# Scores of two units in one run: the order of TensorE's work in a 64-wide causal attention

## The chip, the cores and the metric

The kernel runs on one core of a Trainium2 chip. Its metric is the device time of one execution in microseconds (us). Five engines work side by side, each through a queue of its own and in the order of that queue: TensorE (PE, and PEld for its weight loads), VectorE (DVE), ScalarE (ACT), GpSimd (POOL) and SyncE (SP). They meet through semaphores: an instruction may raise one when it is done, and a wait in a queue holds up all that is behind it in that queue.

## The reference, cut to what matters

The program computes two transformer layers on 4 sequences of 512 tokens of width 256. The first layer is a linear attention and a gated network, the second begins with a 16-wide attention. Its last part holds the attention that the change touches, which is followed by a mixture of experts:

```python
h = _rms(x, ln_w)
q = (h @ wq).reshape(B, S, NHEADS, HEAD_DIM)      # B, S = 4, 512; 32 heads of 64
k = (h @ wk).reshape(B, S, KVHEADS, HEAD_DIM)     # 8 heads
v = (h @ wv).reshape(B, S, KVHEADS, HEAD_DIM)
q, k = _rope(q, k)
scores = jnp.einsum('bqhd,bkhd->bhqk', q, k) / np.float32(np.sqrt(HEAD_DIM))
scores = jnp.where(causal[None, None], scores, jnp.float32(-1e+30))
attn = jax.nn.softmax(scores, -1)
o = jnp.einsum('bhqk,bkhd->bqhd', attn, v).reshape(B, S, NHEADS * HEAD_DIM)
x = x + o @ wo
```

## The kernel before

The wide attention runs in 32 rounds, one for each sequence and each group of four query heads with their key head (`ROUNDS = B * G64`). A round has 16 units. A unit is 128 queries of one head against all keys that they may see; four units of the same queries make a quad. The quads run from the last 128 queries to the first, so units 0 to 3 have 512 keys, 4 to 7 have 384, 8 to 11 have 256 and 12 to 15 have 128.

The order of work is written out by hand in a list of 16 slots, `WIDE`. Slot a begins with the scores of unit a; behind them stands side work, partly of this round (0), partly of the next (1) or of the one before (-1):

```python
9: [("turn_qk", 1, 2), ("turn", 0, 2), ("high", 1, 2), ("qkv", 1, 3)],
10: [("low", 1, 2), ("turn_qk", 1, 3), ("turn", 0, 3)],
11: [("turn", 0, 4), ("high", 1, 3)],
12: [("low", 1, 3), ("turn", 0, 5), ("values", 0, 0), ("values", 0, 1), ("turn_qk", 1, 4), ("values", 0, 2),
     ("values", 0, 3)],
13: [("turn", 0, 6), ("turn_qk", 1, 5)],
14: [("turn_qk", 1, 6), ("project", 0, 0)],
15: [("turn_qk", 1, 7), ("values", 0, 4), ("values", 0, 5), ("values", 0, 6), ("turn", 0, 7)]
```

All engines go through the same list, and each does its own part of an entry, in that order:

- `scores`: TensorE makes two matmuls into one of two banks of PSUM (line 1804), the even units into bank 0, the odd ones into bank 1. VectorE masks the scores, takes their maximum and copies them out (line 1061, with a short read of the accumulator behind it). ScalarE makes the exponentials and their sum (line 1437). Two slots later VectorE inverts the sum (line 1033) and GpSimd scales the row (line 674). As there are two banks, the scores of unit a wait until the maximum of unit a-2 has been read, which is the semaphore `max` at a count of a-1.
- `turn`: TensorE transposes 128 keys of four units (line 1814), steps 0 to 9 in a round; the bank is emptied by VectorE for even steps (line 1068) and by ScalarE for odd ones (line 1450).
- `values`: probabilities times values (line 1826); the last step of a quad is copied out by ScalarE (line 1463).
- `project`: the output projection (line 1835), added to the residual by VectorE (line 1042).
- `qkv`: the projection of 128 tokens of the next round (line 1844). VectorE turns it by the rope (lines 1019 to 1026), GpSimd adds the two halves (line 685).
- `high` and `low`: ScalarE rounds the rotated rows to the matmul's type (line 1467), VectorE makes the rest (line 1081, the low parts).
- `turn_qk`: TensorE transposes these rows (line 1856), tiles 0 to 7 of a round, all through one bank, which ScalarE empties (line 1429) before the next tile may start.

So on VectorE an entry of a slot comes ahead of the maximum of the next slot's unit, whenever the scores of that unit are there. The first round lacks the entries of a round before it, the last one those of a round behind it. `pe_work` issues TensorE's part, and `wide` calls it for each round.

Of the kernel before, what the change touches and what calls it, by code (L numbers as in the profile page):

```python
# [74 lines left out]
def two_layers(nc, x_in, slope, W_qkvu, W_out0, SU_ug, SU_dp, Wscale_ug, Wscale_dp, W_up, W_gate, W_down,  # L75
               Wq1, Wk1, Wv1, Wo1, ln_w, ff_ln_w, wq, wk, wv, wo, wg, w1, w3, w2, consts, out):
    ctx = ExitStack()
    with ctx:
# [7 lines left out]
        bank = [banks[i // 2][:, 512 * (i % 2):512 * (i % 2) + 512] for i in range(8)]  # L86
# [153 lines left out]
        def operands(name, n):  # L240

            return second.enter_context(nc.sbuf_tensor(name, [P, n], F32R))[:]
# [37 lines left out]
        wide_q = operands("wide_q", 2 * R64 * S).rearrange("p (u h n) -> p u h n", u=2, h=R64)  # L280
        wide_k = operands("wide_k", 4 * S).rearrange("p (u h n) -> p u h n", u=2, h=2)
# [138 lines left out]
        def reached(n):  # L420

            return not isinstance(n, int) or n > 0
# [1159 lines left out]
        def _(pe):  # L1582
# [153 lines left out]
            for b in range(B):  # L1736
                pe.wait_ge(f0["x_lo"], 2 * b + 2)
                w, x_h, x_l = wug_hi, x_hi[b % 2], x_lo[b % 2]
                for k in range(IC):
                    n = b * IC + k  # L1740
                    if n >= 2:
                        pe.wait_ge(f0["glu"], n - 1)
                    for j in range(2):
                        at = bank[2 + 2 * (k % 2) + j] if n >= 2 else empty(2 + 2 * (k % 2) + j)
                        lows = wug_lo[2 * j + k // 4]
                        for c in range(DC):
# [3 lines left out]
                            ins = nc.tensor.matmul(at, lows[:, c, P * (k % 4):P * (k % 4) + P], x_h[:, c, :], start=False,  # L1750
                                                   stop=(c == DC - 1))
                    ins.then_inc(f0["up"], 1)
                    lin_side(beside_ffn(b, k))
                for t in range(TB):
# [6 lines left out]
                    at = bank[6 + t // 2][:, D * (t % 2):D * (t % 2) + D]  # L1761
                    for k in range(IC):
# [5 lines left out]
                        ins = nc.tensor.matmul(at, a_lo[:, k, cols], wd_hi[:, k, :], start=False, stop=(k == IC - 1))  # L1768
# [18 lines left out]
            def pe_work(at, ops, it, par, n_y, w_qkv, w_out):  # L1787

                spare = 1 if ops is at.windows["steady"] else 0
                for kind, d, a in ops:  # L1790
                    n = it + d
                    n0 = n * len(at.steps)
                    side = (par + d) % 2
                    if kind == "scores":
                        q, i, sbank = a // 4, a % 4, bank[at.sbank(a)]
                        r, g = at.quads[q]
                        keys = P * at.keys(r)
                        qcols = slice(P * r, P * r + P)
                        if i == 0 and q == 0:
                            pe.wait_ge(at.sem["m_sb"], n * at.turns + at.turns)  # L1800
                        if reached(n * at.units + a - 1):
                            pe.wait_ge(at.sem["max"], n * at.units + a - 1)
                        for w in range(2):
                            ins = nc.tensor.matmul(sbank[:, 0:keys], wide_q[:, side, i, qcols], wide_k[:, side, w, 0:keys],  # L1804
                                                   start=(w == 0), stop=(w == 1))
                        ins.then_inc(at.sem["s_ps"], 1)
                    elif kind == "turn":
                        q, k = at.steps[a]
                        pe.wait_ge(at.sem["norm"], n * at.units + 4 * q + 4)
                        evac = at.sem[("pt_dve", "pt_act")[a % 2]]  # L1810
                        if reached(n * (len(at.steps) // 2) + a // 2):
                            pe.wait_ge(evac, n * (len(at.steps) // 2) + a // 2)
                        for i in range(4):
                            ins = nc.tensor.transpose(bank[PTBANK[a % 2]][:, P * i:P * i + P],  # L1814
                                                      at.prob(4 * q + i)[:, P * k:P * k + P], ident)
                        ins.then_inc(at.sem["t_ps"], 1)
                    elif kind == "values":
                        q, k = at.steps[a]
                        r, g = at.quads[q]
                        pe.wait_ge(at.sem[("pt_dve", "pt_act")[a % 2]], n * (len(at.steps) // 2) + a // 2 + 1)  # L1820
                        if q % at.per_row == 0 and k == 0 and reached(n * TB + q // at.per_row):
                            pe.wait_ge(at.sem["o_sb"], n * TB + q // at.per_row)
                        flags = dict(start=(k == 0), stop=(k == at.keys(r) - 1))
                        pT = at.probsT[:, a, :]
                        for e in range(2):
                            ins = nc.tensor.matmul(bank[OBANK][HD64 * e:HD64 * e + HD64, 0:D], wide_v[:, side, k, :],  # L1826
                                                   pT.rearrange("p (c e n) -> p e c n", e=2, n=P)[:, e], **flags)
                        ins.then_inc(at.sem["pv"], 1)
                    elif kind == "project":
                        pe.wait_ge(at.sem["o_sb"], n * TB + a + 1)  # L1830
                        pe.wait_ge(at.sem["yb"], n_y - spare)
                        ring = at.onT.shape[1]
                        chunks = S // ring // P
                        for c in range(chunks):
                            ins = nc.tensor.matmul(at.ybank("project", a)[:, 0:D], at.onT[:, a % ring, P * c:P * c + P], w_out(n, c),  # L1835
                                                   start=(c == 0), stop=(c == chunks - 1))
                        ins.then_inc(at.sem["y_ps"], 1)
                        n_y = n_y + 1
                    elif kind == "qkv":
                        if reached(n_y):  # L1840
                            pe.wait_ge(at.sem["yb"], n_y - spare)
                        first = S * sequence_of(n) + P * wide_tile(a)
                        for c in range(DC):
                            ins = nc.tensor.matmul(at.ybank("qkv", a)[:, 0:QKV], wide_xT[:, c, first:first + P], w_qkv(n, c),  # L1844
                                                   start=(c == 0), stop=(c == DC - 1))
                        ins.then_inc(at.sem["qkv_ps"], 1)
                        n_y = n_y + 1
                    elif kind == "turn_qk":
                        t, i = a // at.pieces, a % at.pieces
                        if i == 0:  # L1850
                            pe.wait_ge(at.sem["qk"], n * TB + t + 1)
                        if reached(n * at.turns + a):
                            pe.wait_ge(at.sem["m_sb"], n * at.turns + a)
                        src, z, heads = wide_x, P * (R64 if i else 0), (2 if i else R64)
                        for h in range(heads):
                            ins = nc.tensor.transpose(bank[MBANK][:, P * h:P * h + P].bitcast(F32R),  # L1856
                                                      src[:, t % 2, z + P * h:z + P * h + P], ident_r[:])
                        ins.then_inc(at.sem["m_ps"], 1)
# [117 lines left out]
            for b in range(B):  # L1976
# [3 lines left out]
                for c in range(DC):  # L1980
                    for t in range(TB):
                        ins = nc.tensor.transpose(bank[2 * (b % 2) + c][:, P * t:P * t + P],
                                                  hn[:, TB * b + t, P * c:P * c + P], ident)
# [5 lines left out]
            for n, matrix in ((5, later), (6, ones)):  # L1989
                ins = nc.tensor.matmul(bank[n][:, 0:NT * E], matrix, above.rearrange("p t e -> p (t e)"), start=True, stop=True)  # L1990
            ins.then_inc(m5["rank"], 1)
            for t in range(NT):
# [3 lines left out]
                for k in range(TOPK):  # L1996
                    ins = nc.tensor.matmul(bank[7][:, 0:2 * TILES], row_hot[:, t % 4, k, :],
                                           weighed[:, t % 4, k].rearrange("p w j -> p (w j)"),
                                           start=(t == 0 and k == 0), stop=(t == NT - 1 and k == TOPK - 1))
# [14 lines left out]
            for j in range(TILES + 2):  # L2014
                if j < TILES:
# [7 lines left out]
                    for c in range(DC):  # L2023
                        ins = nc.tensor.matmul(bank[j % 2], m_xT[:, j % 2, c, :],  # L2024
                                               w13[:, bass.ds(e, 1), c, :, :].rearrange("p e i d -> p (e i d)"),
                                               start=(c == 0), stop=(c == DC - 1))
# [3 lines left out]
                if 1 <= j <= TILES:  # L2030
# [3 lines left out]
                    for c in range(DC):  # L2034
                        ins = nc.tensor.transpose(bank[4 + (j - 1) % 2][:, P * c:P * c + P], m_a[:, (j - 1) % 2, P * c:P * c + P], ident)
                    ins.then_inc(m5["aT_ps"], 1)
                if j >= 2:
# [3 lines left out]
                    for c in range(DC):  # L2041
                        ins = nc.tensor.matmul(bank[6 + j % 2][:, 0:D], m_aT[:, j % 2, c, :],
                                               w2s[:, bass.ds(experts[j - 2], 1), c, :].rearrange("p e d -> p (e d)"),
                                               start=(c == 0), stop=(c == DC - 1))
# [56 lines left out]
```

## Time and profile before

| | us |
|---|---|
| median of 3 runs | 2030.41 |
| lowest, highest | 2022.88, 2030.51 |
| the profiled execution | 2029.75 |
| its span, first to last instruction | 2027.9 |

The sums go by the profiled execution. TensorE's busy time covers 88% of the span. The wide attention lies between about 784 and 1650 us from the start of the span. Matmuls are recorded from their issue to a modelled end, so that neighbours overlap in the records; the start of the next group tells better than the end how long one holds the engine. Of several instructions in one row, the time is that from the start of the first to the end of the last.

### The profile page before, as it was taken

The numbers are of one execution on the slowest core, as the hardware profiler recorded it, in microseconds if no ns is written. First come the engines' busy times: TensorE is split into PE (matmuls) and PEld (weight loads), VectorE is DVE, ScalarE is ACT, GpSimd is POOL, SyncE is SP. The second block draws the span as 40 slices with busy tenths as digits, with TensorE's granted clock in tenths as the row PEclk, the third lists the DMA queues.
The fourth block names the chain that finished last, engine by engine and source line by source line (L and its number), as shares of the span: only waits on it lengthen the run. The fifth ranks groups of instructions, "written<-read, shape, count | busy, mean of one in ns | idle before, by whom it ended". The sixth has DMA issues, their size and how long they took to land.

```text
span 2027.9 us, 32170 instructions
## 1 busy us (share of the span) xinstructions
PE 1781.9 (88%) x10598; PEld 1204.7 (59%) x10598; DVE 1292.6 (64%) x3898; ACT 1059.4 (52%) x2853; POOL 901.7 (44%) x1012
## 2 busy tenths in 40 slices
PE   4998899968898846999999999999999975799994
PEld 2665678843333324777777777777777755555552
DVE  5775544437888865877777777777778766422222
ACT  3333343325666624666666666666666651344442
POOL 3993000003331003555555555555555551588884
PEclk8998889978999967999999999999999985899997
DMA  5000020000010010000000000000000009255556
GB/s 158 1 1 1 1 63 1 1 0 1 1 42 1 1 44 0 1 1 1 1 1 1 1 1 1 1 1 1 1 1 1 1 3 332 45 83 83 83 83 167
DMA packets 61425, 61.69 MB, mean 30 GB/s; under 512 B 13136, under 2 KB 58320, under 8 KB 61264
## 3 DMA queue, kind: packets, MB, share of 16 engines
q0 software_dynamic: 15360, 20.98, 6.6%
q1 hardware_dynamic: 45904, 38.65, 5.9%
q8 instruction: 90, 1.47, 0.3%
q14 instruction: 71, 0.58, 0.1%
HBM read 40.48 MB, written 19.14 MB: 29 GB/s over the span
## 4 chain that ended last, share of the span: by engine, by line
PE 64%; DVE 15%; ACT 8%; issue 7%; POOL 4%; DMA 2%; SPq 0%; POOLq 0%; DVEq 0%; ACTq 0%
PE banks L1844 8%; PE banks L1804 7%; PE banks L1835 6%; PE banks L1826 5%; PE banks L1814 4%; PE banks L1944 3%; PE banks L1648 3%; PE banks L2024 3%; PE banks L1856 2%; POOL wdT L742 2%; DVE con L1109 2%; PE banks L1710 2%; PE banks L1873 2%; POOL y_rows L756 2%; PE banks L1931 1%
## 5 line engine op out<-in xcount | busy, mean ns | idle before, releaser
L1804 PE MATMUL banks<-wide_k,wide_q 128*128 128x512 f32 (+3 forms) x1024 | 308.9, 384 | 4.7 <-DVE con L1061 1.9
L1437 ACT ACTIVATE wugT<-wugT,con 128x512 f32<-128x512 f32 (+1 forms) x256 | 170.4, 667 | 126.7 <-DVE con L1061 126.7
L674 POOL TENSOR_TENSOR wugT<-wugT,con 128x512 f32<-128x512 f32 (+1 forms) x256 | 232.8, 935 | 2.4 <-DVE con L1033 2.2
L1061 DVE CUSTOM_DVE_ANT_0 wugT<-banks,wide_mask 128x512 f32<-128x512 f32 (+1 forms) x256 | 158.3, 618 | 94.3 <-PE banks L1804 87.9
L685 POOL TENSOR_TENSOR attn<-attn 128x320 f32<-128x320 f32 x128 | 111.3, 870 | 236.4 <-DVE attn L1021 236.4
L1804 PEld LDWEIGHTS banks<-wide_k,wide_q 128*128 128x128 f32 x1024 | 167.4, 190 | 71.4 <-issue 24.8
L1844 PE MATMUL banks<-late,attn 128*128 128x384 f32 x512 | 190.4, 495 | 2.0 <-DVE attn L1026 1.2
L1109 DVE TENSOR_REDUCE con<-banks 128x1 f32<-128x512 f32 x256 | 163.5, 680 | 34.2 <-PE banks L1886 34.0
L1826 PE MATMUL banks<-attn 128*64 128x256 f32 x1280 | 173.2, 392 | 0.0
L1268 DVE TENSOR_TENSOR late<-late,banks 128x256 f32<-128x256 f32 x80 | 33.7, 421 | 196.2 <-ACT late L1570 172.6
L2024 PE MATMUL banks<-w,late 128*128 x320 | 156.2, 611 | 2.4 <-ACT late L1560 1.7
L1081 DVE TENSOR_TENSOR wide_x<-attn,wide_x 128x256 fp32r<-128x256 f32 (+1 forms) x256 | 144.0, 601 | 19.6 <-ACT wide_x L1467 19.6
L756 POOL DMA_INDIRECT y_rows<-xnT,scatter_at x80 | 127.0, 1587 | 34.3 <-issue 22.0
L1814 PE MATMUL banks<-con,wugT 128*128 128x128 f32 x896 | 138.6, 277 | 0.1
L1835 PE MATMUL banks<-late,attn 128*128 128x256 f32 x512 | 137.1, 390 | 0.7 <-ACT attn L1463 0.7
L1856 PE MATMUL banks<-ident_r,wide_x 128*128 128x128 f32 x768 | 110.7, 254 | 25.7 <-ACT wide_k L1429 12.7
L674 POOL TENSOR_TENSOR attn<-attn,con 128x128 f32<-128x128 f32 x128 | 49.7, 399 | 175.2 <-DVE con L1033 175.2
L1450 ACT ACTIVATE attn<-banks 128x512 f32<-128x512 f32 x160 | 94.2, 589 | 49.8 <-PE banks L1814 49.7
L1482 ACT ACTIVATE wugT<-banks 128x512 f32<-128x512 f32 x172 | 93.6, 599 | 47.4 <-PE banks L1873 45.6
L1856 PEld LDWEIGHTS banks<-ident_r,wide_x 128*128 128x128 f32 x768 | 84.8, 141 | 56.4 <-issue 28.1
L1844 PEld LDWEIGHTS banks<-late,attn 128*128 128x128 f32 x512 | 92.9, 193 | 40.7 <-issue 1.8
L1068 DVE COPY attn<-banks 128x512 f32<-128x512 f32 x160 | 109.3, 683 | 7.1 <-PE banks L1814 7.1
(308 smaller groups left out, 4098.6 us busy)
## 6 DMA issues: line engine op xcount, KB each, us to landing
w<-in_L_ffn_w_dram SPq DMA_DIRECT2D x32, 256.0 KB, 5.6
late<-in_L_ffn_w_dram SPq DMA_DIRECT2D x16, 256.0 KB, 6.2
y_rows<-wqkv1T SPq DMA_DIRECT2D x1, 2176.0 KB, 7.9
x<-in_L_attn_x_dram SPq DMA_DIRECT2D x4, 512.0 KB, 9.1
late<-in_L_ffn_wq_dram SPq DMA_DIRECT2D x2, 1024.0 KB, 7.5
late<-in_L_ffn_wo_dram SPq DMA_DIRECT2D x1, 2048.0 KB, 8.6
h_rows<-wugT SPq DMA_DIRECT2D x1, 2048.0 KB, 8.6
y_rows<-x SPq DMA_DIRECT2D x1, 2048.0 KB, 12.7
```

The lines of the kernel that those rows point to most:

```text
L674: nc.gpsimd.tensor_tensor(p, p, rinv[:, m:m + 1].to_broadcast([P, n]), ALU.mult).then_inc(at.sem["norm"], 1)
L756: nc.gpsimd.indirect_dma_start(y_rows[j % 2], bass.IndirectOffsetOnAxis(ap=scatter_at[:, j:j + 1], axis=0), m_y[:, j % 4, :], None, comput ...
L1061: nc.vector.tensor_tensor_reduce(at.prob(a)[:, 0:kk], sc, wide_mask[:, S - kk:S], -1.0, 3.0e38, ALU.add, ALU.min, negmax[:, a:a + 1]).then ...
L1109: nc.vector.tensor_reduce(n_max[:, s % 4, j // 4, j % 4, e:e + 1], bank[3 + (2 * pair + e) % 3], AX, ALU.max, negate=True).then_inc(n1["ma ...
L1437: nc.scalar.activation(at.prob(m)[:, 0:n], at.prob(m)[:, 0:n], ACT.Exp, bias=negmax[:, m:m + 1], scale=-1.0, accum_out=rowsum[:, m:m + 1]) ...
L1804: ins = nc.tensor.matmul(sbank[:, 0:keys], wide_q[:, side, i, qcols], wide_k[:, side, w, 0:keys], start=(w == 0), stop=(w == 1))
L1814: ins = nc.tensor.transpose(bank[PTBANK[a % 2]][:, P * i:P * i + P], at.prob(4 * q + i)[:, P * k:P * k + P], ident)
L1826: ins = nc.tensor.matmul(bank[OBANK][HD64 * e:HD64 * e + HD64, 0:D], wide_v[:, side, k, :], pT.rearrange("p (c e n) -> p e c n", e=2, n=P) ...
L1835: ins = nc.tensor.matmul(at.ybank("project", a)[:, 0:D], at.onT[:, a % ring, P * c:P * c + P], w_out(n, c), start=(c == 0), stop=(c == chu ...
L1844: ins = nc.tensor.matmul(at.ybank("qkv", a)[:, 0:QKV], wide_xT[:, c, first:first + P], w_qkv(n, c), start=(c == 0), stop=(c == DC - 1))
L1856: ins = nc.tensor.transpose(bank[MBANK][:, P * h:P * h + P].bitcast(F32R), src[:, t % 2, z + P * h:z + P * h + P], ident_r[:])
L2024: ins = nc.tensor.matmul(bank[j % 2], m_xT[:, j % 2, c, :], w13[:, bass.ds(e, 1), c, :, :].rearrange("p e i d -> p (e i d)"), start=(c == ...
```

## The change

For the scores alone, the loop in `pe_work` acts on every second slot. In an even slot a TensorE issues the scores of unit a and then those of unit a+1, each with its own wait for `max` and its own semaphore. Then comes the side work of slot a. In the odd slot that follows there are no scores left, and its side work comes directly behind. The lists of the other engines stay as they are.

```diff
-                    if kind == "scores":
-                        q, i, sbank = a // 4, a % 4, bank[at.sbank(a)]
+                    if kind == "scores" and a % 2 == 0:
+                        q = a // 4
                         r, g = at.quads[q]
                         keys = P * at.keys(r)
                         qcols = slice(P * r, P * r + P)
-                        if i == 0 and q == 0:
+                        if a == 0:
                             pe.wait_ge(at.sem["m_sb"], n * at.turns + at.turns)
-                        if reached(n * at.units + a - 1):
-                            pe.wait_ge(at.sem["max"], n * at.units + a - 1)
-                        for w in range(2):
-                            ins = nc.tensor.matmul(sbank[:, 0:keys], wide_q[:, side, i, qcols], wide_k[:, side, w, 0:keys],
-                                                   start=(w == 0), stop=(w == 1))
-                        ins.then_inc(at.sem["s_ps"], 1)
+                        for unit in (a, a + 1):
+                            if reached(n * at.units + unit - 1):
+                                pe.wait_ge(at.sem["max"], n * at.units + unit - 1)
+                            for w in range(2):
+                                ins = nc.tensor.matmul(bank[at.sbank(unit)][:, 0:keys], wide_q[:, side, unit % 4, qcols],
+                                                       wide_k[:, side, w, 0:keys], start=(w == 0), stop=(w == 1))
+                            ins.then_inc(at.sem["s_ps"], 1)
                     elif kind == "turn":
```

## Rows read from the trace of the kernel before

**Rows 1.** The page: busy us (share, instructions) of each engine; granted clock in 40 slices.

```profile
PE 1781.9 (88%) x10598; PEld 1204.7 (59%) x10598; DVE 1292.6 (64%) x3898; ACT 1059.4 (52%) x2853; POOL 901.7 (44%) x1012
PEclk8998889978999967999999999999999985899997
```

**Rows 2.** TensorE's timeline, one round: start us, us, engine, line, operation, count [idle before].

```profile
1003.70 0.71 PE L1804 MATMUL banks<-wide_k,wide_q 128*128 128x512 f32 x2
...
1013.41 0.62 PE L1804 MATMUL banks<-wide_k,wide_q 128*128 128x384 f32 x2
...
1014.62 1.13 PE L1835 MATMUL banks<-late,attn 128*128 128x256 f32 x4
...
1019.14 1.46 PE L1844 MATMUL banks<-late,attn 128*128 128x384 f32 x4
...
1022.17 0.44 PE L1804 MATMUL banks<-wide_k,wide_q 128*128 128x128 f32 x2
1022.45 0.62 PE L1814 MATMUL banks<-con,wugT 128*128 128x128 f32 x4
1023.00 1.08 PE L1826 MATMUL banks<-attn 128*64 128x256 f32 x8
...
1025.49 0.44 PE L1804 MATMUL banks<-wide_k,wide_q 128*128 128x128 f32 x2
1025.77 0.62 PE L1814 MATMUL banks<-con,wugT 128*128 128x128 f32 x4
1026.38 0.36 PE L1856 MATMUL banks<-ident_r,wide_x 128*128 128x128 f32 x2
1026.58 0.41 PE L1804 MATMUL banks<-wide_k,wide_q 128*128 128x128 f32 x2
1027.40 0.51 PE L1856 MATMUL banks<-ident_r,wide_x 128*128 128x128 f32 x4 [0.41 <-ACT wide_k L1429]
1027.75 1.10 PE L1835 MATMUL banks<-late,attn 128*128 128x256 f32 x4
1028.49 0.53 PE L1804 MATMUL banks<-wide_k,wide_q 128*128 128x128 f32 x2
1028.85 0.34 PE L1856 MATMUL banks<-ident_r,wide_x 128*128 128x128 f32 x2
...
1030.97 0.71 PE L1804 MATMUL banks<-wide_k,wide_q 128*128 128x512 f32 x2
```

**Rows 3.** Timeline of VectorE in the same round.

```profile
1013.48 0.07 DVE L1061 DVE_READ_ACCUMULATOR2_ANT con<- 128x1 f32 x1
...
1020.63 0.49 DVE L1019 TENSOR_TENSOR attn<-banks,con 128x320 f32<-128x320 f32 x1 [0.42 <-PE banks L1844]
...
1021.71 0.40 DVE L1061 CUSTOM_DVE_ANT_0 wdT<-banks,wide_mask 128x256 f32<-128x256 f32 x1
1022.03 0.08 DVE L1061 DVE_READ_ACCUMULATOR2_ANT con<- 128x1 f32 x1
1022.03 1.40 DVE L1081 TENSOR_TENSOR wide_x<-attn,wide_x 128x256 fp32r<-128x256 f32 x2
...
1023.43 0.40 DVE L1061 CUSTOM_DVE_ANT_0 wdT<-banks,wide_mask 128x256 f32<-128x256 f32 x1
...
1025.01 0.67 DVE L1081 TENSOR_TENSOR wide_x<-attn,wide_x 128x256 fp32r<-128x256 f32 x2 [0.31 <-ACT wide_x L1467]
```

**Rows 4.** Timeline of ScalarE in the same round.

```profile
1026.87 0.38 ACT L1429 ACTIVATE wide_k<-banks 128x256 fp32r<-128x256 f32 x1
```

**Rows 5.** Timeline of GpSimd in the same round.

```profile
1022.49 0.80 POOL L674 TENSOR_TENSOR wdT<-wdT,con 128x256 f32<-128x256 f32 x1
```

**Rows 6.** Timeline of TensorE in two earlier stages.

```profile
137.03 1.05 PE L1708 MATMUL banks<-con,early 128*128 128x1 f32 x8 [1.46 <-ACT even L1327]
...
321.96 0.50 PE L1748 MATMUL banks<-x_hi,wug_hi 128*128 128x512 f32 x1 [1.38 <-DVE glu L974]
```

**Rows 7.** A stretch: its us; PE, PEld, DVE, ACT, POOL busy; granted clock.

```profile
138.20:141.60 3.40, 3.40 (x9) 2.69 (x9) 3.36 (x5) 1.14 (x3) 3.32 (x3) 0.51 0.02 5
```

## The prediction

> **What bounds the kernel now.** I read the page first, for the share of each engine and for where the clock drops [rows 1], then one steady round of the wide stage on TensorE, instruction by instruction [rows 2], then VectorE, ScalarE and GpSimd beside it [rows 3 to 5]. The reader is to see three things.
>
> First, the period. Unit 0 of one round starts at 1003.70 us, unit 0 of the next at 1030.97: 27.27 us. The stage has 32 rounds, so some 872 of the 2027.9 us of the span are this pattern, nearly all at full clock. TensorE is recorded as busy nearly throughout; its gaps are small and each of them is a meeting with another engine.
>
> Second, the meetings. Unit 12 starts at 1022.17 although the transposes ahead of it were through before; it waits for VectorE's maximum of unit 10, whose read-out begins at 1022.03 [rows 2, 3]. So from the start of a read-out to the waiting scores it takes 0.14 us. The transposes of tile 6 of the next round (1027.40) stand still for 0.41 us, until ScalarE has emptied the bank of tile 5 (1026.87 to 1027.25) [rows 2, 4]. Tile 5 itself (1026.38) comes 0.61 us after the transposes of step 6.
>
> Third, how far VectorE is behind at that place. Its queue runs in the order of the list: after the QKV tile of slot 9 it does the rope of that tile (from 1020.63), the maximum of unit 10 (1021.71), the low parts of slot 10 (1022.03, 1.40 us), and only then the maximum of unit 11 (1023.43) [rows 3]. Today nobody waits for that last one: unit 13, which needs it, is issued at 1025.49, after all side work of slot 12.
>
> **What the change does to this.** It adds and removes no instruction, and no DMA; on VectorE, ScalarE and GpSimd nothing moves in the queue. On TensorE each odd unit moves ahead of the side work of the even slot before it, and so does its wait for the maximum of two units earlier. As the queue is in order, everything behind that wait stands too: the side work of both slots, and through it ScalarE and VectorE, which wait for its banks. So for each of the eight pairs (a, a+1) the question is whether the maximum of unit a-1 has been read when unit a is through.
>
> For seven pairs it has. The nearest of them is pair 6, 7: unit 6 starts at 1013.41 and holds TensorE some 0.4 us, and the maximum of unit 5 is read out at 1013.48, so unit 7 can start at 1013.62; cost between 0 and 0.2 us, taken as 0, because the next work is released by something later anyway: the project at 1014.62 waits for ScalarE's copy of the output, which comes after the exponential of unit 5 [rows 2, 3]. For the same reason I take the other shifts in slots 0 to 9 as nothing: unit 5 now runs ahead of the QKV tile of slot 4 (cost between 0 and 0.3 us a round), while the merged pairs save one return to the scores each (a gain between 0 and 0.1 us in that stretch); both end in the same meeting at 1014.62, whose chain starts on VectorE, which was not idle before it. I enter +0.02 for all of these.
>
> **Pair 12, 13.** Unit 12 still starts at 1022.17, and the next group starts 0.28 us later, at 1022.45 [rows 2]. Unit 13 is now next, and needs unit 11. Unit 10's maximum takes from 1021.71 to its read-out at 1022.03, 0.32 us; unit 11's, of the same size, starts at 1023.43, so it is read out from 1023.75 and unit 13 starts at 1023.75 + 0.14 = 1023.89 [rows 3]. This chain begins at the end of the QKV tile of slot 9 (1019.14 + 1.46 = 1020.60), which stands in the same place in both orders, so it does not move. TensorE idles 1023.89 - 1022.45 = 1.44 us, then runs unit 13 for 0.28, and the transposes of step 5, which started at 1022.45, start at 1024.17: **+1.72 us** on everything behind.
>
> The uncertain term is the low parts inside the chain. They took 1.40 us at 1022.03 with GpSimd at work beside them (1022.49 to 1023.29) and 0.67 us at 1025.01 [rows 3, 5]. What GpSimd does there follows the same rope in both orders, so I take 1.40; at 0.67 the stall would be 0.73 shorter. The Trainium skill, "SBUF — State Buffer", under "SBUF: two separate sides", says that a VectorE operation with two SBUF inputs and a GpSimd operation that reads SBUF exclude each other whole. By that rule the low parts could not have begun before 1023.29 and would end near 1023.96, and the stall would be some 0.5 us longer; the row of unit 11 has them done by 1023.43, so here the measurement decides.
>
> **What comes back after it.** Four credits in slots 12 to 15 [rows 2, 4]:
> - Unit 13 no longer stands between the values of slot 12 and the transposes of step 6: these take its place, 1025.77 - 1025.49 = -0.28.
> - Tile 5 was 0.61 us behind the start of step 6, of which four transposes and the turn to another kind take about 0.5 (the four transposes of step 5, at 1022.45, have the next group 0.55 behind them, at 1023.00, with no wait between). Its bank is now free in time, as ScalarE has had 1.4 us more: -0.11 (0 to -0.24).
> - Units 14 and 15 run where TensorE waited for tile 5 to be emptied; of 1.02 us between tile 5 and tile 6, ScalarE's eviction with its two hand-overs needs about 0.92 if it starts at once (first released 0.4 us after 1026.38, then 0.38, then 0.15): -0.10 (0 to -0.41, the whole idle time).
> - Unit 15 no longer stands between the project (1027.75) and tile 7: from 1028.49 to 1028.85 are 0.36, of which the start is recorded ahead of the project's last columns; taken as -0.20 (-0.11 to -0.36).
>
> Sum of a round: 1.72 + 0.02 - 0.28 - 0.11 - 0.10 - 0.20 = **+1.05 us**. It holds in the first round and the 30 steady ones; the last has no QKV tile of a next round, so no rope and no low parts ahead of unit 11, and is taken as unchanged. 31 x 1.05 = 32.6. The profiled execution took 2029.75 us (span 2027.9 and 1.85 around it), 0.66 below the median of the three runs; 2029.75 + 32.6 = 2062.4, and against the median 2030.41 + 32.6 = **2063 us**.
>
> **Bounds.** With the low parts at 0.67 the round gains 0.73: +0.32, in 31 rounds 10 us, 2040; with all four credits at their far ends as well (1.29 instead of 0.69) it is -0.28, 9 us less than now, 2022. With only the first credit, and pair 6, 7 and unit 5 at their full 0.2 and 0.3: 1.72 - 0.28 + 0.5 = 1.94, 60 us, 2090. Not all of these go one way; the forecast's own range is 2047 to 2080.
>
> **Rivals.**
> (1) *Not slower: VectorE is not what unit 13 meets.* If the maximum of unit 11 were read before unit 12 is through, there would be no stall, and a round would keep what the merged runs save: unit 15's place (0.20), the wait at tile 5 (0.11) and some of the tile 6 wait (0.10), 0.4 us, in 31 rounds 12 us: 2018. The point from which it decides: unit 11 read out at 1022.31 instead of 1023.75, so 1.44 us earlier. For it: the scores of unit 11 are in their bank earlier than before. Against it: VectorE was not waiting for these scores at 1023.43, it came from the low parts without a pause, and those it can't pass [rows 3]. Break-even is 1.05 us earlier, which more than the fast low parts (0.73) would be needed for. 0.07.
> (2) *No change that can be told:* fast low parts, with the credits between middle and full: 2022 to 2040 (Bounds). Low parts at 0.67 were seen where GpSimd ran beside them for a shorter stretch; nothing in the change brings that about in slot 10. 0.05.
> (3) *Slower than forecast: the clock.* TensorE now idles about 1.4 us in each round. In this trace an idle of 1.38 us before 321.96 left the clock at 1.00, and after one of 1.46 us before 137.03 the granted clock was 0.51 from 138.2 to 141.6, the lower of its two levels (1.2 GHz) [rows 6, 7]. A fall like this costs half of its 3.4 us, 1.7 us, in a stage that TensorE bounds; in every round 31 x 1.7 = 53 on top, 2116, in a third of them 2081. For it: the new idle lies between the two. Against: the work around it is dense, and of the two the one that lost the clock is the longer. The Trainium skill, "TensorE: Matmul & The Clock Gate", Part 1, under "A second HAM failure mode: psum-queue depth-cycling", tells of a kernel whose short waits for PSUM banks between groups of matmuls let the clock swing between its levels; this is that pattern, and by that rule (3) would be the likeliest. The shorter waits of every round before the change, 0.41 us among them, have not done it here. 0.11.
>
> **How the numbers follow.** Forecast 0.77, rival (1) 0.07, (2) 0.05, (3) 0.11. The range 2043 to 2086 holds the forecast nearly whole and about half of (3); it leaves out (1), most of (2) and the full clock loss, below 2 in 10. A measurement of this kernel can tell about 0.5% (10 us) from no change: faster by more than that 0.05 (most of 1), within it 0.08 (rest of 1, most of 2, a little of the forecast's low end), slower 0.87.
>
> **What would show it.** In the profile of the changed kernel: a period of about 28.3 us between starts of unit 0; one idle gap of TensorE before the second 128-column scores of each round, released by VectorE's unit maximum (line 1061), 31 times; as unit 12's record lasts to 1022.17 + 0.44 = 1022.61, the gap is recorded as some 1.3 us, about 40 us in all; the rope after the fourth QKV tile some 16.9 us after unit 0, as now; the idle before tile 6 smaller than 0.41; clock 1.00 through the stage. The forecast is wrong in size if the low parts of slot 10 change their duration, wrong in kind if the longest wait of a round is before another line, or if the clock drops.

## The result, and the profile after

The changed kernel takes 2077.19 us (median of 4 runs, 2075.42 to 2081.72) against 2029.75 us of the kernel before (the median of 4 runs as well): a ratio of 1.0245, 95% interval 1.0216 to 1.0273. It is slower by about 47 us, where 33 were forecast. The profiled execution took 2075.77 us, its span is 2074.0.

The lines of the page that answer to [rows 1]; the last one is the group of the scores, whose line is now 1805 (all lines behind it move by one as well). Below it stands the same group on the page of before:

```profile
span 2074.0 us, 32170 instructions
PE 1798.0 (87%) x10598; PEld 1207.9 (58%) x10598; DVE 1284.1 (62%) x3898; ACT 1073.5 (52%) x2853; POOL 903.0 (44%) x1012
PEclk9999999959999968999999999999999995999997
L1805 PE MATMUL banks<-wide_k,wide_q 128*128 128x512 f32 (+3 forms) x1024 | 250.7, 362 | 45.6 <-DVE con L1061 42.5
```

```profile
L1804 PE MATMUL banks<-wide_k,wide_q 128*128 128x512 f32 (+3 forms) x1024 | 308.9, 384 | 4.7 <-DVE con L1061 1.9
```

The number of instructions is the same, and TensorE's busy share hardly moved. What is new is the last number of the group: TensorE sat idle for 42.5 us ahead of scores, until VectorE's unit maximum, where it had been 1.9.

One round on TensorE, where the clock held (unit 0 at 897.47, the next unit 0 at 925.77), against [rows 2]:

```profile
897.47 1.17 PE L1805 MATMUL banks<-wide_k,wide_q 128*128 128x512 f32 x4
...
908.48 1.13 PE L1836 MATMUL banks<-late,attn 128*128 128x256 f32 x4
...
912.99 1.46 PE L1845 MATMUL banks<-late,attn 128*128 128x384 f32 x4
...
916.02 0.44 PE L1805 MATMUL banks<-wide_k,wide_q 128*128 128x128 f32 x2
917.74 0.44 PE L1805 MATMUL banks<-wide_k,wide_q 128*128 128x128 f32 x2 [1.28 <-DVE con L1061]
918.01 0.62 PE L1815 MATMUL banks<-con,wugT 128*128 128x128 f32 x4
918.57 1.08 PE L1827 MATMUL banks<-attn 128*64 128x256 f32 x8
...
921.07 0.66 PE L1815 MATMUL banks<-con,wugT 128*128 128x128 f32 x4
921.48 0.37 PE L1857 MATMUL banks<-ident_r,wide_x 128*128 128x128 f32 x2
921.69 0.62 PE L1805 MATMUL banks<-wide_k,wide_q 128*128 128x128 f32 x4
922.42 0.51 PE L1857 MATMUL banks<-ident_r,wide_x 128*128 128x128 f32 x4
...
925.77 0.71 PE L1805 MATMUL banks<-wide_k,wide_q 128*128 128x512 f32 x2
```

The round takes 28.30 us instead of 27.27. Unit 12 starts 18.55 us after unit 0, unit 13 20.27 us after it; between them TensorE is idle. VectorE in the same round, against [rows 3]:

```profile
914.48 0.49 DVE L1019 TENSOR_TENSOR attn<-banks,con 128x320 f32<-128x320 f32 x1 [0.40 <-PE banks L1845]
...
915.55 0.40 DVE L1061 CUSTOM_DVE_ANT_0 wdT<-banks,wide_mask 128x256 f32<-128x256 f32 x1
915.88 0.08 DVE L1061 DVE_READ_ACCUMULATOR2_ANT con<- 128x1 f32 x1
915.88 1.40 DVE L1081 TENSOR_TENSOR wide_x<-attn,wide_x 128x256 fp32r<-128x256 f32 x2
...
917.28 0.40 DVE L1061 CUSTOM_DVE_ANT_0 wdT<-banks,wide_mask 128x256 f32<-128x256 f32 x1
917.61 0.08 DVE L1061 DVE_READ_ACCUMULATOR2_ANT con<- 128x1 f32 x1
```

The maximum of unit 11 is read out at 917.61, behind low parts of again 1.40 us, and unit 13 starts 0.13 us later.

Not every round is like this one. Of the 30 rounds between the first and the last, 18 take 28.3 us and 12 take 29.8, counted from the starts of their unit 0. Here is such a round, again on TensorE, and below it the stretch in which it differs (stretch, its us, busy us of PE, PEld, DVE, ACT and POOL, granted clock, DMA share and rate):

```profile
839.38 1.17 PE L1805 MATMUL banks<-wide_k,wide_q 128*128 128x512 f32 x4
...
859.64 0.44 PE L1805 MATMUL banks<-wide_k,wide_q 128*128 128x128 f32 x2 [1.28 <-DVE con L1061]
859.91 0.62 PE L1815 MATMUL banks<-con,wugT 128*128 128x128 f32 x4
860.47 1.96 PE L1827 MATMUL banks<-attn 128*64 128x256 f32 x8
...
869.17 1.17 PE L1805 MATMUL banks<-wide_k,wide_q 128*128 128x512 f32 x4
```

```profile
860.50:863.90 3.40, 3.40 (x17) 1.83 (x18) 0.94 (x5) 1.69 (x6) 1.06 (x2) 0.50 0.00 0
```

This round takes 29.79 us. After the idle the granted clock is 0.50 for 3.4 us, the lower level (1.2 GHz), and the eight matmuls of the values take 1.96 us instead of 1.08.

So the stage accounts for the time. From the first scores to the last it took 917.4 us (777.3 to 1694.7) against 864.2: 53.1 us more. Of this, 30 rounds by 1.03 us are 31, 12 longer rounds by another 1.51 us are 18, the first round took 33.8 us instead of 28.9 (one stall, and more time at the lower clock with which the stage begins), and the last one gave 0.7 back. In the profiled execution the stages ahead of it happened to be 6.7 us shorter; their code is the same in both.

### The profile page after: what moved, and what is told of

Same layout as the page of the kernel before. It is cut to its first block, busy times and chain, and to the rows that moved or that the text cites. A ratio compares the mean times of both kernels' runs of the same rounds, so it can differ in the third digit from the quotient of the medians.

```text
span 2074.0 us, 32170 instructions
## 1 busy us (share of the span) xinstructions
PE 1798.0 (87%) x10598; PEld 1207.9 (58%) x10598; DVE 1284.1 (62%) x3898; ACT 1073.5 (52%) x2853; POOL 903.0 (44%) x1012
## 4 chain that ended last, share of the span: by engine, by line
PE 64%; DVE 19%; issue 7%; POOL 4%; ACT 4%; DMA 2%; SPq 0%; POOLq 0%; DVEq 0%; ACTq 0%
PE banks L1827 8%; PE banks L1845 6%; PE banks L1815 6%; PE banks L1805 6%; PE banks L1836 5%; DVE wide_x L1081 3%; PE banks L1945 3%; PE banks L1857 3%; PE banks L1648 3%; PE banks L2025 3%; POOL wdT L742 2%; DVE con L1109 2%; PE banks L1874 2%; PE banks L1710 2%; PE banks L1932 2%
## 5 line engine op out<-in xcount | busy, mean ns | idle before, releaser
L1805 PE MATMUL banks<-wide_k,wide_q 128*128 128x512 f32 (+3 forms) x1024 | 250.7, 362 | 45.6 <-DVE con L1061 42.5
L1805 PEld LDWEIGHTS banks<-wide_k,wide_q 128*128 128x128 f32 x1024 | 163.0, 191 | 97.0 <-DVE con L1061 58.8
L1827 PE MATMUL banks<-attn 128*64 128x256 f32 x1280 | 190.1, 422 | 0.0
L1081 DVE TENSOR_TENSOR wide_x<-attn,wide_x 128x256 fp32r<-128x256 f32 (+1 forms) x256 | 141.4, 591 | 33.8 <-ACT wide_x L1467 33.8
L1857 PE MATMUL banks<-ident_r,wide_x 128*128 128x128 f32 x768 | 117.8, 266 | 15.3 <-DVE wide_x L1081 8.8
L1827 PEld LDWEIGHTS banks<-attn 128*64 128x64 f32 x1280 | 83.5, 146 | 61.1 <-issue 35.1
```

What stands on the lines that cost most here:

```text
L1081: ins = nc.vector.tensor_tensor(dst(1), whole, high, ALU.subtract)
L1805: ins = nc.tensor.matmul(bank[at.sbank(unit)][:, 0:keys], wide_q[:, side, unit % 4, qcols], wide_k[:, side, w, 0:keys], start=(w == 0), st ...
```

## The experiments

Three explanations stood against each other. M: the loss comes from unit 13 alone, which meets VectorE's low parts, and the idle there also costs the clock. G: merging costs in each pair, as side work stands behind a second wait. K: the clock falls have nothing to do with the idle at unit 13.

### Seven pairs merged, 12 and 13 as before

```diff
+                    merged = a // 2 != 6
-                    if kind == "scores" and a % 2 == 0:
+                    if kind == "scores" and (a % 2 == 0 or not merged):
...
-                        for unit in (a, a + 1):
+                        for unit in (a, a + 1) if merged else (a,):
```

> Seven of the eight pairs run merged as in the change; units 12 and 13 stand as before it. Theory M (unit 13 meets VectorE's low parts, and the idle there costs the clock as well): no stall, a round of 27.0 to 27.3 us, granted clock 1.00 through the stage, 2020 to 2033 us. Rival G (merging costs in each pair, because side work stands behind a second wait): seven eighths of the 47 us stay, about 2070.

Measured: 2027.53 us, a ratio of 0.9987 (0.9973 to 1.0002). TensorE's timeline has the round at 27.12 us (unit 0 at 897.16 and at 924.28), and its largest idle is at tile 6:

```profile
897.16 1.17 PE L1806 MATMUL banks<-wide_k,wide_q 128*128 128x512 f32 x4
...
920.93 0.51 PE L1858 MATMUL banks<-ident_r,wide_x 128*128 128x128 f32 x4 [0.19 <-ACT wide_k L1429]
...
924.28 1.17 PE L1806 MATMUL banks<-wide_k,wide_q 128*128 128x512 f32 x4
```

Seven merged pairs cost nothing and save 0.15 us a round. G falls.

### Units 12 and 13 alone merged

The same edit with `merged = a // 2 == 6`.

> Units 12 and 13 alone are merged, the other fourteen stand as before the change. M: the whole loss, with an idle of about 1.3 us before unit 13 in each round, a round of 28.3 to 28.5 us where the clock holds, some rounds 1.5 us longer where it falls, 2070 to 2085 us. G: an eighth of the loss, about 2036.

Measured: 2065.24 us, 1.0183 (1.016 to 1.0207). The stall is there in each round but the last, and the round takes 28.44 us (899.18 to 927.62):

```profile
899.18 0.71 PE L1806 MATMUL banks<-wide_k,wide_q 128*128 128x512 f32 x2
...
917.65 0.44 PE L1806 MATMUL banks<-wide_k,wide_q 128*128 128x128 f32 x2
919.37 0.44 PE L1806 MATMUL banks<-wide_k,wide_q 128*128 128x128 f32 x2 [1.29 <-DVE con L1061]
...
927.62 0.71 PE L1806 MATMUL banks<-wide_k,wide_q 128*128 128x512 f32 x2
```

One pair brings the whole stall, as M says. But the time is 5 us below the expected range: in the profiled execution only one of the 30 rounds lost the clock, with an idle of the same length. So the idle at unit 13 does not by itself settle how often the clock falls. The rounds of the two versions differ in what the other pairs do and in their length (28.44 against 28.30 us), and no run separates these; what else decides stays open.

### The idle filled

Matmuls that nobody reads go between unit 12 and the wait of unit 13, into the bank of the QKV tile of slot 9, which VectorE has emptied by then.

```diff
                         for unit in (a, a + 1):
+                            for _ in range(6 if unit == 13 else 0):
+                                nc.tensor.matmul(at.ybank("qkv", 3), wide_q[:, side, 0, qcols], wide_k[:, side, 0, :], start=True, stop=True)
                             if reached(n * at.units + unit - 1):
```

> The change, with six matmuls of 512 columns (1.3 us) that nobody reads, into a bank that is free there, between unit 12 and the wait of unit 13: TensorE waits as long as in the change but is not idle. M: unit 13 starts as late as in the change, every round takes 28.3 us, the clock stays at 1.00, so only the stall is left: 2058 to 2066 us. Rival K (the clock falls have another cause than this idle): some 12 rounds stay at 29.8 and the time at 2077.

Measured: 2063.57 us, 1.0172 (1.0155 to 1.0189). First TensorE's timeline at unit 13, then the stage (columns as in the stretch above):

```profile
917.89 0.44 PE L1807 MATMUL banks<-wide_k,wide_q 128*128 128x128 f32 x2
918.17 1.58 PE L1803 MATMUL banks<-wide_k,wide_q 128*128 128x512 f32 x6
919.61 0.44 PE L1807 MATMUL banks<-wide_k,wide_q 128*128 128x128 f32 x2
```

```profile
811.00:1680.00 869.00, 861.08 (x5351) 627.89 (x5352) 640.08 (x2487) 584.37 (x1750) 454.34 (x616) 1.00 0.00 1
```

Unit 13 starts 1.72 us behind unit 12, exactly as in the change (917.74 - 916.02), all 30 rounds take 28.3 us and the clock stays at 1.00. More work on TensorE made the kernel 14 us faster than the change. K falls. What is left is the stall by itself: 2063.57 against the 2028.78 of the kernel before in the same series, some 35 us.

### A third of the filling

Two of these matmuls instead of six.

> The change with two of the matmuls of 512 columns that nobody reads instead of six: TensorE is idle for some 0.85 us instead of 1.28 before unit 13, which starts as late as ever. If the falls of the clock follow from the length of the idle, they are gone or rare and the time is that of the wholly filled version, 2061 to 2067 us. Rival: any idle of this size at this place is enough, some 12 rounds of 29.8 us stay, 2077.

Measured: 2062.47 us, 1.017 (1.0148 to 1.0193).

```profile
915.47 0.44 PE L1807 MATMUL banks<-wide_k,wide_q 128*128 128x128 f32 x2
915.75 0.68 PE L1803 MATMUL banks<-wide_k,wide_q 128*128 128x512 f32 x2
917.19 0.44 PE L1807 MATMUL banks<-wide_k,wide_q 128*128 128x128 f32 x2 [0.77 <-DVE con L1061]
```

An idle of 0.77 us is left before unit 13, and no round loses the clock: 30 rounds of 28.3 us. The rival falls: at this place an idle of 1.28 us was followed by falls and one of 0.77 was not. Whether it is the shorter idle or the two matmuls more that does it, this run does not tell.

### The low parts behind the maximum of unit 11

The change, with one entry of the list moved; only VectorE acts on it.

```diff
-                10: [("low", 1, 2), ("turn_qk", 1, 3), ("turn", 0, 3)],
-                11: [("turn", 0, 4), ("high", 1, 3)],
+                10: [("turn_qk", 1, 3), ("turn", 0, 3)],
+                11: [("low", 1, 2), ("turn", 0, 4), ("high", 1, 3)],
```

> The change, with the entry of the low parts moved from the head of slot 10 to the head of slot 11, so that VectorE takes the maximum of unit 11 ahead of them; no other engine has work in this entry. M: the idle before unit 13 falls from about 1.3 us to between 0 and 0.3, the round to 26.9 to 27.3, the clock holds, 2018 to 2032 us. G: no difference to the change, 2077. A third case: the low parts are now late for the transposes of tile 4 in slot 12 and the wait goes there, some 0.4 us a round, 2040.

Measured: 2021.68 us, 0.9967 (0.9948 to 0.9985), and a round of 26.98 us. VectorE's timeline around unit 11, then TensorE's at units 12 and 13:

```profile
913.63 0.40 DVE L1061 CUSTOM_DVE_ANT_0 wdT<-banks,wide_mask 128x256 f32<-128x256 f32 x1
913.96 0.08 DVE L1061 DVE_READ_ACCUMULATOR2_ANT con<- 128x1 f32 x1
913.96 1.04 DVE L1081 TENSOR_TENSOR wide_x<-attn,wide_x 128x256 fp32r<-128x256 f32 x2
```

```profile
913.70 0.84 PE L1805 MATMUL banks<-wide_k,wide_q 128*128 128x128 f32 x4
914.38 0.62 PE L1815 MATMUL banks<-con,wugT 128*128 128x128 f32 x4
```

Unit 13 now follows unit 12 with no recorded idle; the transposes start 0.68 us after unit 12 instead of 1.99 (918.01 - 916.02). The same merge with the same waits is faster than the kernel before once VectorE's queue has another order. This shows the place of the cause: the low parts ahead of unit 11.

### The move without the merge

> The order of scores as before the change, and only the low parts of slot 10 moved to the head of slot 11, so that what the move does by itself is seen. Theory M (the merge gains about 0.2 to 0.3 us a round once unit 13 does not wait): unmerged, nobody waits for the maximum of unit 11, so the move alone is worth 0 to 0.15 us a round (the transposes of tile 5), a round of 27.1 to 27.3, 2025 to 2032 us. Rival L (the gain of the version with the merge and the move comes from the move alone): a round of 27.0, 2021.

Measured: 2019.56 us, 0.9972 (0.9953 to 0.9991), a round of 27.09 us (893.17 to 920.26). Both expectations missed: the time lies below M's range, the round between M's and L's. The move alone is worth 0.18 us a round, more than I thought, and the merge of all pairs on top of it 0.11; so rival L holds for the larger part of the 0.29. The gain of the move is at tile 5, where M looked for it: tile 5 starts 0.38 us after the transposes of step 6 (915.24 and 915.62) instead of 0.61. By the times the two can't be told apart (10 single runs of this one lie between 2011 and 2027); by the length of the rounds they can.

### Which pairs to merge

Two versions with the move, and one without it: `merged = a // 2 != 2` leaves out pair 4/5, whose second unit goes ahead of the QKV tile of slot 4; `a // 2 in (0, 1, 4, 7)` merges four pairs.

> The low parts moved to slot 11, and all pairs merged but 4/5. M: against the version with all eight pairs the project of slot 7 starts some 0.1 to 0.2 us earlier, a round of 26.8 to 26.95, 2014 to 2021 us. Rival: unit 5's place does not matter, a round of 26.98 and 2021 to 2022.

> The low parts moved to slot 11, and pairs 0/1, 2/3, 8/9 and 14/15 merged. M: like the version with all pairs but 4/5 within 0.1 us a round, as pairs 6/7, 10/11 and 12/13 end in a wait that is there anyway: 26.8 to 27.0, 2014 to 2022 us. Rival: each merged pair brings its own 0.05, so that four bring less than seven, 27.1 and 2025.

> The low parts where they were; only pairs 0/1, 2/3, 8/9 and 14/15 are merged, those whose second unit finds its maximum read long before and which bring no unit ahead of the QKV tile of slot 4. M: no new wait, and without unit 5 ahead of that tile the project of slot 7 starts as early as before the change; a round of 26.9 to 27.1, 2017 to 2025 us. Rival: what such a pair saves is lost again in the next meeting, a round of 27.1 as with seven pairs, 2027.

| low parts | merged pairs | round, us | time, us | ratio (95%) |
|---|---|---|---|---|
| moved | all but 4/5 | 26.89 | 2013.82 | 0.9953 (0.993 to 0.9976) |
| moved | 0/1, 2/3, 8/9, 14/15 | 26.87 | 2015.29 | 0.9949 (0.9935 to 0.9963) |
| as before | 0/1, 2/3, 8/9, 14/15 | 27.04 | 2022.12 | 0.9972 (0.9957 to 0.9986) |

The round of the second row, from TensorE's timeline (unit 0 at 889.74 and at 916.61):

```profile
889.74 1.17 PE L1806 MATMUL banks<-wide_k,wide_q 128*128 128x512 f32 x4
...
916.61 1.17 PE L1806 MATMUL banks<-wide_k,wide_q 128*128 128x512 f32 x4
```

All three rounds are in M's ranges. Leaving out pair 4/5 takes 0.09 us off the round with all pairs (26.98). Without that pair the project of slot 7 starts 10.93 us after unit 0 instead of 11.00, 0.07 us earlier where M had 0.1 to 0.2. The pairs beyond the four add nothing. The first two rows beat both kernels by about half a per cent and 3%.

## Why the prediction was right and where it was wrong

**The stall: right, in place and size.** Pair 12/13 alone meets a maximum that is not there; the low parts take 1.40 us as entered. The transposes of step 5 start 20.54 us after unit 0 (20.47 forecast). The seven other pairs bring no wait; the sum for all that is ahead of unit 12, entered as +0.02, is +0.08 (the project of slot 7 starts at 11.01 instead of 10.92, the QKV tile of slot 9 at 15.52 instead of 15.44). By the version without pair 4/5, some 0.07 of it comes from unit 5's place.

**The credits: right within 0.1 us.** Against the round before, the transposes of step 6 start 1.53 us later, tile 5 1.33, tile 6 1.25 and the next round 1.03. The four credits are therefore 0.26, 0.20, 0.08 and 0.22, where 0.28, 0.11, 0.10 and 0.20 were entered. The sum of a round is +1.03 for a forecast of +1.05, and the two filled versions, in which the clock holds, take 2063.6 and 2062.5 us, which is the forecast time.

**The clock: wrong.** The step that failed is the weighing of rival (3). I gave it 0.11 and expected "clock 1.00 through the stage", because "the work around it is dense" and the shorter idle of the two in [rows 6] had kept the clock. So the clock entered the sum with nothing. In fact 12 of 30 rounds lost it, 18 us, and the time, 2077, is nearer to what the rival gave for a third of the rounds (2081) than to the forecast, 2063. The prediction's own sign of being wrong in kind, "if the clock drops", is there. The forecast's own range went up to 2080, but for other terms, smaller credits and larger shifts; that it takes in 2077 is luck as far as the clock goes. The price of one fall, taken as half of 3.4 us or 1.7, measured 1.51. The profile of before had two idles of almost the same length, one with and one without a fall, and that alone should have kept me from betting that 31 new ones of this kind would all keep it. The rule of the Trainium skill that stood beside the rival ("TensorE: Matmul & The Clock Gate", Part 1, "A second HAM failure mode: psum-queue depth-cycling") spoke against the forecast. With all pairs merged the trace sides with the rule in 12 of 30 rounds: short waits for a bank let the clock swing. With one pair merged it does so in 1 of 30.

**The sentence on the shared port: wrong.** I set the row of the low parts against the rule of the Trainium skill ("SBUF — State Buffer", "SBUF: two separate sides"), and worked from it that the low parts had to wait for all of GpSimd's work. That rule says that, of a VectorE operation with two SBUF inputs and a GpSimd operation that reads SBUF, the one that starts first has the shared port for its whole instruction. The row holds two instructions, and taken apart they agree with the rule. VectorE's two, each from a narrow window of its timeline, then GpSimd beside them:

```profile
915.88 0.78 DVE L1081 TENSOR_TENSOR wide_x<-attn,wide_x 128x256 fp32r<-128x256 f32 x1
...
916.59 0.70 DVE L1081 TENSOR_TENSOR wide_x<-attn,wide_x 128x128 fp32r<-128x128 f32 x1
```

```profile
915.51 0.87 POOL L685 TENSOR_TENSOR attn<-attn 128x320 f32<-128x320 f32 x1 [0.45 <-DVE attn L1021]
916.33 0.80 POOL L674 TENSOR_TENSOR wdT<-wdT,con 128x256 f32<-128x256 f32 x1
917.43 0.62 POOL L674 TENSOR_TENSOR wdT<-wdT,con 128x256 f32<-128x256 f32 x1 [0.30 <-DVE con L1033]
```

The first low part ends at 916.66, after GpSimd's addition (916.38); GpSimd's scaling then takes 0.80 us instead of the 0.62 of the next one; the second low part ends at 917.29, after that scaling (917.13). This reads as two engines taking turns at one port, though that is not shown: no run took GpSimd's work away. My 1.40 was right only because I took it from the row.

## What to carry to other kernels

When work of two slots is put in one run, each wait in it moves ahead of the side work that used to cover it. Find for every such wait the instruction that releases it, and look at what its engine has queued ahead of it: here the place of one entry of 1.4 us made the difference between 2.5% slower than before (2077 us) and 0.3% faster (2022 us). And price a new idle of TensorE not by its length alone: where the trace shows idles of that length with and without a fall of the clock, the fall belongs in the sum.

## What was not expected

TensorE got faster by being given useless work: two or six matmuls in the idle before unit 13 left the unit where it was and brought 14 us, by the clock alone. And an idle of the same length, 1.28 against 1.29 us, was followed by the lower clock in 12 of 30 rounds with all pairs merged, and in 1 of 30 with one pair; why is not known.
